# A weighting multiply with a PSUM operand: one instruction of 128x2304 or nine of 128x256

**Trace summary.** The page is one execution under the profiler, slowest core; times in us unless marked ns, Lnnn a source line. Parts: engine busy times, 40 slices in busy tenths (PEclk is TensorE's granted clock), DMA queues, the critical chain, the costliest instruction groups (busy, mean ns, idle before and its releaser), DMA issues.

```text
span 6969.2 us, 44667 instructions
## 1 busy us (share of the span) xinstructions
PE 3716.8 (53%) x11434; PEld 1965.9 (28%) x11434; DVE 5165.9 (74%) x4204; ACT 1073.8 (15%) x1631; POOL 4454.3 (64%) x4677
## 2 busy tenths in 40 slices
PE   7243251451574526634765346526756663396968
PEld 4121121220231204412322124313223431243533
DVE  5879788797788668966877679767877986535546
ACT  2010100101111002211110022111111221112334
POOL 0777777777777777777777777777777777400000
PEclk9576675675787758876887678767878876698989
DMA  4453644644444333465443334654433446311057
GB/s 119 143 170 106 192 142 134 195 127 158 144 131 130 108 108 121 135 239 170 133 126 111 108 117 131 204 184 142 131 118 105 136 153 207 106 36 52 35 184 186
DMA packets 547319, 954.27 MB, mean 137 GB/s; under 512 B 283920, under 2 KB 349456, under 8 KB 531088
## 3 DMA queue, kind: packets, MB, share of 16 engines
q0 software_dynamic: 221184, 604.27, 27.8%
q1 hardware_dynamic: 326032, 348.77, 15.4%
HBM read 792.34 MB, written 160.37 MB: 137 GB/s over the span
## 4 chain that ended last, share of the span: by engine, by line
POOL 42%; issue 21%; DVE 15%; PE 14%; DMA 4%; ACT 2%; SPq 1%; DVEq 0%; POOLq 0%; ACTq 0%
POOL ring L423 42%; PE PS L774 14%; DVE ring L1492 5%; DVE dbuf L1498 3%; DMA ring<-table,idx_stage 1%; DMA img<-d_dram 1%; DVE PS L1640 1%; ACT img L1179 1%; DVE sm L1954 1%; DVE img L1923 0%; DVE sm L1977 0%; DVE sm L1970 0%; DVE img L1981 0%; SPq L670 0%; DVE stats L1556 0%
## 5 line engine op out<-in xcount | busy, mean ns | idle before, releaser
L423 POOL DMA_INDIRECT ring<-table,idx_stage x4608 | 4431.7, 962 | 1413.7 <-issue 1372.1
L1498 DVE TENSOR_REDUCE dbuf<-ring 128x64 f32<-128x2304 f32 x512 | 2072.2, 4047 | 30.2 <-DMA d_dram<-dbuf 1.7
L774 PE MATMUL PS<-img,wb_sb 128*128 128x512 f32 (+1 forms) x3328 | 1628.3, 649 | 452.7 <-DVE img L1810 255.0
L1492 DVE TENSOR_TENSOR ring<-ring,PS 128x2304 f32<-128x2304 f32 x480 | 1224.5, 2551 | 628.1 <-DMA ring<-table,idx_stage 617.2
L774 PE MATMUL PS<-img,wa_sb 128*128 (+2 forms) x2848 | 844.0, 627 | 598.6 <-DVE img L1906 221.8
L774 PEld LDWEIGHTS PS<-img,wb_sb 128*128 128x128 f32 x3328 | 685.5, 210 | 1362.3 <-issue 1087.0
L774 PEld LDWEIGHTS PS<-img,wa_sb 128*128 128x128 f32 (+1 forms) x2848 | 368.2, 164 | 1044.9 <-issue 980.4
L466 POOL MEMSET img<- 128x6745 f32 x1 | 5.7, 5720 | 710.3 <-DMA o_dram<-img 710.3
L774 PE MATMUL PS<-sm,params 128*128 128x4 f32 (+2 forms) x42 | 11.2, 341 | 759.9 <-DVE sm L1540 710.9
L1179 ACT ACTIVATE img<-PS,sm 128x512 f32<-128x512 f32 x384 | 247.5, 680 | 1028.8 <-PE PS L774 1017.2
L774 PE MATMUL PS<-wa_sb,cb 128*128 128x108 f32 (+1 forms) x1024 | 241.5, 403 | 305.9 <-DVE cb L1561 245.9
(11 more groups left out here) (206 smaller groups left out, 3341.0 us busy)
## 6 DMA issues: line engine op xcount, KB each, us to landing
ring<-table,idx_stage POOLq DMA_INDIRECT x4608
table<-cb SPq DMA_DIRECT2D x64, 512.0 KB, 6.0
img<-y_dram SPq DMA_DIRECT2D x64, 512.0 KB, 6.4
q_dram<-img SPq DMA_DIRECT2D x32, 1024.0 KB, 4.2
img<-q_dram SPq DMA_DIRECT2D x32, 1024.0 KB, 7.0
img<-in_x SPq DMA_DIRECT2D x8, 2048.0 KB, 12.1
y_dram<-cb SPq DMA_DIRECT2D x64, 256.0 KB, 2.2
d_dram<-dbuf SPq DMA_DIRECT2D x128, 128.0 KB
```

Of the source, the lines that this page charges most:

```text
L423: nc.gpsimd.indirect_dma_start(out=ring[:, g, p * CORNERS * GC:(p + 1) * CORNERS * GC], out_offset=None, in_=tab[b], in_offset=bass.Indire ...
L774: return nc.tensor.matmul(o, l, r, start=start, stop=stop, **kw)
L1492: last = vec.tensor_tensor(rg, rg, weights.unsqueeze(2).to_broadcast([P, n, GC]), ALU.mult)
L1498: vec.tensor_reduce(dbuf[:, j, g * GC:(g + 1) * GC], ring[:, g, :].rearrange("p (k c) -> p c k", c=GC), AX_X, ALU.add).then_inc(sem("ring_ ...
```

**Timings so far.**

| | before |
|---|---|
| median of three runs | 6984.18 us |
| profiled execution, its own time | 6971.01 us |
| profiled span | 6969.2 us |
| VectorE busy | 5165.9 us (74%) |
| GpSimd busy | 4454.3 us (64%) |
| TensorE busy (matmul) | 3716.8 us (53%) |
| ScalarE busy | 1073.8 us (15%) |
| 4608 indirect DMAs on GpSimd, busy | 4431.7 us, 962 ns each |
| 480 multiplies 128x2304 with PSUM weights | 1224.5 us, 2551 ns each |
| 512 reductions 128x2304 to 128x64 | 2072.2 us, 4047 ns each |

**Computes.**

```python
def tap(xi, yi, w):
    valid = (xi >= 0) & (xi < Wi) & (yi >= 0) & (yi < Hi)
    idx = jnp.clip(yi, 0, Hi - 1) * Wi + jnp.clip(xi, 0, Wi - 1)
    v = jnp.take_along_axis(flat, idx.reshape(B, 1, -1), axis=2)
    v = v.reshape(B, Cc, *xi.shape[1:])
    return v * (w * valid.astype(img.dtype))[:, None]
# _grid_sample: four corners of each sampling point
return tap(x0, y0, (1 - wx) * (1 - wy)) + tap(x0 + 1, y0, wx * (1 - wy)) \
     + tap(x0, y0 + 1, (1 - wx) * wy) + tap(x0 + 1, y0 + 1, wx * wy)
...
samp = _grid_sample(img, sg)                      # (n*G, GC, H*W, 9)
dout = (samp * mr).sum(-1)                        # mr: softmax mask, 9 points
```

**Modification.** In the parts with the weights in PSUM, the multiply of a unit is cut into K2 = 9 instructions of 4 weights x 64 channels = 256 columns, one for each sampling point. The weights are read at the same places of the bank. The semaphore is still raised by the last instruction alone. In the other part nothing changes: with PARTS = 4 the two expressions for the start of the weights are the same.

```diff
@@ -1483,12 +1483,12 @@
                     else:
                         dve.sem_inc(sem("wt_moved"), 1)
                 dve.wait_ge(sem(f"gathered{g}"), t * (16 * K2) + 16 * K2 * (b * TILES + 1))
-                parts = 1 if stream.apart else PARTS
+                parts = K2 if stream.apart else PARTS
                 n = K2 * CORNERS // parts
                 for part in range(parts):
                     rg = ring[:, g, part * n * GC:(part + 1) * n * GC].rearrange("p (k c) -> p k c", c=GC)
-                    weights = wps[:, g * n:(g + 1) * n] if stream.apart \
-                        else seg(wt, t * (PTS * CORNERS) + (g * PARTS + part) * n, n)
+                    weights = wps[:, (g * parts + part) * n:(g * parts + part + 1) * n] if stream.apart \
+                        else seg(wt, t * (PTS * CORNERS) + (g * parts + part) * n, n)
                     last = vec.tensor_tensor(rg, rg, weights.unsqueeze(2).to_broadcast([P, n, GC]), ALU.mult)
                 last.then_inc(sem("weighted"), 1)
```

**Forecast.** GpSimd's gathers were taken to set the pace, with VectorE behind; 12 to 27 us lost in three full stretches and some 5 us at other edges were put as 6984 + 20 = 7004 us, range 6988 to 7040.

**Effect.** Change in run time: +0.41%.

The changed kernel took 7012.12 us (median of eight runs, 7010.1 to 7017.44) against 6984.39 us for the kernel before: 27.7 us longer, ratio 1.0041 with a 95% interval of 1.003 to 1.0052. The two profiled executions lie somewhat further apart (6971.01 and 7007.4 us, spans 6969.2 and 7005.6 us), so the traces show 36.4 us to be found, not 27.7. Each trace is of one execution; the size of the change is taken from the medians, and the traces are read for where it arises.

The account below looks back on a forecast made before the run.

Parts of the forecast that it names:

- The price of a cut: VectorE's multiply: some 0.066 us fixed cost per further instruction, eight more 0.53 us a unit, from 2.55 to about 3.08 us.
- the rival in which they do not: VectorE's multiply: short instructions don't overlap, each cut costs 0.15 us, the time nears 7050 us; no separate chance given.
- Most of the work was absorbed: VectorE over 480 units: most of 254 us added falls into its 651 us of waiting for gathers and costs nothing.
- everything after the last gather would follow unchanged: The kernel's end, after GpSimd's last gather: it follows unchanged, and GpSimd never regains time once held back.
- the three full stretches: At 2700, 4200 and 5400 us, with another image's attention on VectorE: 4 to 9 us lost each, 12 to 27 together.
- some 4 us of idle time: VectorE in each full stretch: idle time set, with the four ring slots, against 9.5 us more work.
- The waits near 4 us: GpSimd's longest waits for VectorE in the kernel before, near 4 us, said to stand in the three full stretches.
- The small edges elsewhere: Edges of other parts of the kernel: short waits may add some 5 us.

**Why the prediction was right.**

**The direction and the size.** 7004 us was forecast, 20 us slower, with a range of 6988 to 7040; the kernel took 7012.12, 27.7 us slower. The main cause is the forecast one: GpSimd's gathers set the pace at about 11.25 us a unit (nine gathers into one of the four slots of the ring), and VectorE, with 0.52 us more work a unit, can no longer catch up behind them in L2a, the loop in which the attention of another image is computed. With nine instructions in that loop alone, 96 of 480 units, the kernel took 18.4 us more than before; with nine in all the other 384 units it took 3.2 us more.

**The price of a cut held.** It was read from a neighbouring form with both operands in SBUF: a further instruction of 576 columns cost 0.667 us where the columns are worth 0.60, so 0.066 us of fixed cost. With the weights in PSUM nine instructions of 256 columns took 3.07 us against 2.55: 0.065 us each, and eighteen of 128 columns 3.65 us, again 0.065. A single one shows 414 ns, and nine of these would be 3.7 us; consecutive instructions overlap by about 0.08 us, and the rival in which they do not, with 1.2 us a unit, falls. The time of 7050 us that the prediction gave this rival was too low as well: with eighteen instructions, 1.10 us more a unit, the kernel took 123.9 us more than before, not 66. The Trainium skill states in *Vector Engine (DVE) Microarchitecture Reference*, section 5.2, about 75 ns an instruction after queue overlap, from streams of 1024 columns and more; this trace has 65 at 256 and 128 columns. The Trainium skill gives in *VectorE: DVE Perf Modes*, in the section on the TRN2 errata, (N + 151) / 0.96 ns for an fp32 tensor_tensor add of 512 or 2048 columns. Carried over to this multiply, that is an estimate of 424 ns for 256 columns and 291 for 128; measured were 414 and 278. That section of the Trainium skill also asks for tiles of at least 512 elements, because many small tiles each pay the latency. Here that is true of VectorE's busy time, and most of it cost nothing.

**Most of the work was absorbed.** The prediction said that of some 254 us added to VectorE most would fall into its waits for gathers. The multiplies' busy time grew by 247 us, these waits shrank by 204 us, and the kernel took 27.7 us longer. It also said that everything after the last gather would follow unchanged: that part took 950.4 us before and 950.0 after.

**The step that was mis-sized** is the loss of the three full stretches, the passes through L2a. It was put at 18 units and 9.5 us of added work each, less some 4 us of idle time and an unnamed amount for the ring's slots: 4 to 9 us each, 12 to 27 together. The 18 units came from the windows at 98% busy. But the loop is four turns of eight units, 32 in all, and the cuts add 32 x 0.52 = 17 us to each. What is set against it is not idle time inside the full windows but the slack that the ring still had at the loop's exit, that is, how long a slot had been free when GpSimd began to fill it: 9.3, 6.4 and 6.3 us before, less 0.8, at which GpSimd has to wait. That leaves 8.1, 11.0 and 11.1 us; the trace has 8.3, 10.1 and 10.3, which is 28.7 us of the 34.7 by which GpSimd's run grew between the two profiled executions. So there is luck in how near the forecast came: the added work was put 7 us too low for each pass, and the 4 us named as absorbing it were 1.5 to 4.5 us too little, so the two errors partly cancel. The larger part of the loss, some 18 us, stands at the loop's exit, at which the prediction did not look: there GpSimd had waited no longer than its usual gap of 0.30 us, and now it waited up to 4.3, 7.3 and 6.7 us. The waits near 4 us that the prediction placed in the full stretches stand ahead of them, at the loop's entry (2644 us and the like), where VectorE serves no unit for some 33 us.

**Why slack and not idle time.** VectorE took 42.8 us for four units and the attention work between them, GpSimd 45.3 us for their gathers. It won 2.5 us on GpSimd every four units and had at least 13 us in hand in the last turn before the exit. With the cuts it needs 44.8 us and wins 0.5. Its busy share in the fullest window, 146.8 us of 150, is the same in both traces and shows nothing of this. Two runs bear the account out. With eighteen instructions the four units took 47.1 us, slower than GpSimd, and the kernel 123.9 us more than before: 2.1 times the added work, 4.5 times the loss, and 110 to 125 us had been worked out from this account. For each pass through the loop it gives 32 x 1.10 us less the same slack, 27 to 30 us; the trace has 26 to 29. With nine instructions but three quarters of the attention's query normalisation taken out of the loop, so that four units took 43.1 us, the kernel took only 4.1 us more than before, and the exit waits were gone; the same work left out of the kernel before brought 6.5 us. So relieved, the cuts cost 10.6 us in place of 27.7, and in the traces they lengthened GpSimd's run by 4.5 us in place of 34.7.

**The small edges elsewhere** were put at 5 us; the run with cuts only outside the attention loop has 3.2, with an interval that reaches from nothing to 12.

**What stays open.** The kernel with the cuts and without most of the normalisation was expected 7 to 14 us over the kernel before and was 4.1. The run in which only the normalisation was left out may explain that (it also shortens the entry waits), but its interval runs from 12 us faster to 1 us slower, and in its trace GpSimd's run is only 0.5 us shorter than before. How much of the 10.6 us belongs to the entries is not settled. Nor is it shown why the cuts inside the loop and those outside it, each alone, add up to 21.6 us and together cost 27.7; the intervals allow for the difference.

**What to carry to other kernels.**

When a background stream on one engine is served by another through a ring, compare their periods in the tightest loop, not their busy shares: here 42.8 against 45.3 us for four units. The difference between them is the speed at which a backlog heals, and a loss appears as soon as the backlog from the loop's entry has not healed when the next disturbance comes. So in this kernel the price of more work on the follower was (work added in that loop) minus (slack left at its exit), spent once for each pass; beyond that every us counted. Outside the loop 0.52 us more a unit cost next to nothing, but 1.10 us more a unit did cost, some 41 us: another stretch had then become tight. A cut of a VectorE instruction costs about 0.065 us: nearly free in a loop with room, while all 3840 of them together cost this kernel 28 us, for the most part through its one tight loop.

**What the runs showed of the hardware.**

The fixed cost of a back-to-back VectorE instruction did not depend on its length down to 128 columns: 0.066 us at 576 columns from SBUF, 0.065 at 256 and 0.065 at 128 columns with one operand in PSUM. A single one's shown duration exceeds its columns (at 1.04 ns each, the slope between the durations at 576 and 2304 columns) by about 0.147 us. So the shown durations of consecutive instructions overlap, and their sum, 4320 x 414 ns = 1788 us, overstates the work; the busy time counts an overlap once and is right: 1471.9 us for 480 multiplies of 3.07 us. Neither 3840 nor 8160 further instructions on VectorE slowed GpSimd's gathers, which took 962 ns on average with one and with nine instructions and 961 with eighteen.
